# Moving the SBUF tiles of a TensorE-bound graph attention kernel to other addresses

## Chip, cores, metric

One Trainium2 chip, all 8 cores. Each core computes 16 of the 128 samples alone, with no traffic between cores. The time is the device time of the slowest core in microseconds (us), the median of several runs. The profile shows one further execution.

## What is computed

The input x is 128 x 128 x 384 (sample, node, feature) in float32, and adj is a 0/1 matrix of 128 x 128 for each sample. Two layers of attention over the graph, then a residual and a layer norm:

```
for l in range(2):
    m_left, m_right = h @ W_left[l].T, h @ W_right[l].T
    u_left, u_right = h @ m_left.T / sqrt(384), h @ m_right.T / sqrt(384)
    u = u_left * upper triangle of adj (with diagonal) + u_right * transposed strict upper triangle
    e = exp(u) * adj;  attention = e / (sum(e) + 1e-10)
    ctx = attention @ (h @ W_lin[l].T + b_lin[l])
    h = relu(layer_norm(ctx, a, b, eps=1e-3, ddof=1))
out = layernorm(x + h)
```

## The kernel before

The 16 samples of a core are four quads of 4 samples. A unit is one layer of one quad; there are 8 units, in the order (0,0), (0,1), (0,2), (1,0), (0,3), (1,1), (1,2), (1,3) as (layer, quad), and `u % 2` picks one of two buffers of each paired tile. The program is written out by hand: every engine has its own list of instructions, and they meet through semaphores.

Every float32 product is made of three matmuls: an operand is split into a high part, rounded to the type fp32r, and a low part, the rest. `three_passes` (lines 438 to 441) issues high x high, high x low and low x high into the same PSUM sum; each of the three has its own weight load. In `three_passes(out, a, b)` the a side is loaded as weights (128 columns of 4 bytes, so 512 bytes of each partition) and the b side is streamed (moving operand). The groups of matmuls of one unit on TensorE are:

- `sides`, 6 groups of 9 matmuls: weights from `ws_hi`, `ws_lo` (slices of 512 bytes), moving `h_hi`, `h_lo`, 512 columns of 4 bytes (256 columns in the last unit, which goes in halves).
- `linear`, 4 groups of 9: weights from `h_hi`, `h_lo`, moving `wl_hi`, `wl_lo`, 384 columns.
- `scores`, 4 groups of 9: weights from `h_hi`, `h_lo`, moving `g_hi`, `g_lo`, 256 columns.
- `context`, 4 groups of 3: weights from `p_hi`, `p_lo`, moving one row of `lin_hi`, `lin_lo`, that is HX = 386 columns: 384 features, a column of ones (for the sum of the attention) and a column of zeros. The four contexts of a unit stand between the `sides` groups of the next unit.

ScalarE writes each high part (`h_hi` line 607, `g_hi` 638, `lin_hi` 648, `p_hi` 666) and takes the context out of PSUM into a row of `y` (line 678). VectorE writes `g_lo` (816) and `p_lo` (865) and adds the bias into `lin32` (827). GpSimd writes `h_lo` (1168) and `lin_lo` (1173). Tiles in SBUF lie one behind the other in the order in which `sb(name, shape, dtype)` is called, each at the next multiple of 32 bytes; the first of the kernel's own tiles starts at byte 16512 of each partition. The tile `y` has rows of HX = 386 numbers, and so have the four `lin` tiles before the change. The raw weights of the start land in `z_t`, `x_res` and `y`, which are free then.

The line that reads the `lin` tiles on TensorE (in `context`):

```
o, ps, lins = ctx_bank(b)[:, 0:HX], (p_hi[s][:, b, :], p_lo[s][:, b, :]), (lin_hi[s][:, b, :], lin_lo[s][:, b, :])
```

Of the kernel before, what the change touches and what calls it, by code (L numbers as in the profile page):

```python
# [25 lines left out]
P = 128  # L26
QB = 4


def gnn_attention_resnorm_kernel(nc, x_nat, x0_t, x_t, adj_pair, w0_blocks, w1_side, w_lin_t, rows, cols, out):  # L30
    fp32, fp32r, bf16, i32 = mybir.dt.float32, mybir.dt.float32r, mybir.dt.bfloat16, mybir.dt.int32
    ALU, ACT = mybir.AluOpType, mybir.ActivationFunctionType

    B, S, H = x_nat.shape
    L = w_lin_t.shape[0]
    NQ = B // QB
    HC = H // P
# [3 lines left out]
    BW = 32  # L41
    NB = P // BW
    HX = H + 2
    NM = 3
    WARM_UP, WARM_BETWEEN = 10, 3
    assert S == P and L == 2 and B % QB == 0 and NQ >= 4 and H % P == 0 and QS == 512
# [18 lines left out]
    def quad(u):  # L65
        return UNITS[u][1]

    def is_unit(u, l=None):
        return 0 <= u < NU and (l is None or layer(u) == l)
# [21 lines left out]
    def path_count(u, b, gpsimd):  # L91

        return sum(by_gpsimd(v, c) == gpsimd for v in range(u + 1) if layer(v) == 1 for c in range(QB) if (v, c) <= (u, b))
# [43 lines left out]
    def soft_part_of(u, b):  # L137
        return next(i for i, bs in enumerate(soft_parts(u)) if b in bs)

    ctx = ExitStack()  # L140
    with ctx:
        def sb(name, shape, dt=fp32):
            return ctx.enter_context(nc.sbuf_tensor(name, shape, dt))
# [2 lines left out]
            return ctx.enter_context(nc.semaphore(name))  # L146


        ws_hi = sb("ws_hi", [P, L, 2, HC, H], fp32r)
        ws_lo = sb("ws_lo", [P, L, 2, HC, H], fp32r)  # L150
        wl_hi = sb("wl_hi", [P, L, HC, H], fp32r)
# [3 lines left out]
        row_tab = sb("row_tab", [P, 4, H])  # L155
        b_lin = [row_tab[:, 0, :], row_tab[:, 1, :]]
        a_row, b_row = row_tab[:, 2, :], row_tab[:, 3, :]
        col_tab = sb("col_tab", [P, 2, HC])
        use_right = sb("use_right", [P, QB, S], i32)
        exponents = sb("exponents", [P, 2, QB])  # L160
        warm = sb("warm", [P, 512], bf16)


        bias_hi, bias_lo = sb("bias_hi", [P, H], fp32r), sb("bias_lo", [P, H], fp32r)
        row_mean = sb("row_mean", [P, S], fp32r)


        def pair(name, shape, dt=fp32):
            return [sb(f"{name}{n}", shape, dt) for n in range(2)]

        h32 = pair("h32_", [P, HC, QS])
        h_hi, h_lo = pair("h_hi", [P, HC, QS], fp32r), pair("h_lo", [P, HC, QS], fp32r)
        lin_hi, lin_lo = pair("lin_hi", [P, QB, HX], fp32r), pair("lin_lo", [P, QB, HX], fp32r)
        p_hi, p_lo = pair("p_hi", [P, QB, S], fp32r), pair("p_lo", [P, QB, S], fp32r)
        y = pair("y", [P, QB, HX])
        stat, mv = pair("stat", [P, QB, 6]), pair("mv", [P, QB, 2])
        sd, eps_s, den, k_ln = (pair(n, [P, QB]) for n in ("sd", "eps_s", "den", "k_ln"))
        stat_o, mv_o = pair("stat_o", [P, QB, 6]), pair("mv_o", [P, QB, 2])
        var_o, rstd_o, nb_o = (pair(n, [P, QB]) for n in ("var_o", "rstd_o", "nb_o"))
        nb_ln = pair("nb_ln", [P, QB])  # L180


        g_hi = sb("g_hi", [P, HC, QB, 2 * S], fp32r)
        g_lo = sb("g_lo", [P, HC, QB, 2 * S], fp32r)
        lin32 = sb("lin32", [P, QB, H])
        masks = [sb(f"masks{n}", [P, 2, QS]) for n in range(NM)]
        adj_nat = sb("adj_nat", [P, QS])
        z_t = sb("z_t", [P, NB, HC, QB, BW])
        x_res = sb("x_res", [P, QB, H])

        ps_r = ctx.enter_context(nc.psum_tensor("ps_r", [P, RING, QB, S], fp32))
        ps_u = ctx.enter_context(nc.psum_tensor("ps_u", [P, QB, 2 * S], fp32))
# [24 lines left out]
        def ctx_bank(b):  # L217
            return ps_c[:, b % 2, :]
# [78 lines left out]
        def soft_count(u, i):  # L297

            return u + i + 1
# [42 lines left out]
        def _(sp):  # L342
# [10 lines left out]
            def load_x(u):  # L353
                if u >= 2:

                    sp.wait_ge(h_hi_done, HC * (u - 1))
                    wait_h_lo(sp, u - 2, HC - 1)
                sp.dma_start(h32[u % 2][:, :, :].rearrange("p c n -> p (c n)"), x_t[quad(u), :, :]).then_inc(xt_loaded[quad(u)], 16)

            def load_masks(q):  # L360
                if q >= 1:
                    sp.wait_ge(mask_done, q)
                if q >= NM:
                    sp.wait_ge(p_full_done, UNIT_OF[1, q - NM] + 1)
                sp.dma_start(masks[q % NM][:, 1, :], adj_pair[q, :, 1, :]).then_inc(adj_loaded, 16)
                sp.dma_start(adj_nat[:, :], adj_pair[q, :, 0, :]).then_inc(adj_loaded, 16)
# [13 lines left out]
            def move_blocks(u):  # L380

                v = UNIT_OF[1, quad(u)]
                sp.wait_ge(h_hi_done, HC * (v - 1))
                wait_h_lo(sp, v - 2, HC - 1)
                sp.wait_ge(turned, QB * (before(u, 0) + 1))
                for a in range(NB):
                    for f in range(NB):
                        sp.dma_start(h32_blocks(v)[BW * f:BW * (f + 1), a, :, :, :],
                                     z_t[BW * a:BW * (a + 1), f, :, :, :]).then_inc(z_moved, 16)
# [18 lines left out]
            for u in range(NU):  # L408
# [4 lines left out]
                if is_unit(u + 2, 0):  # L413
                    load_x(u + 2)
                if is_unit(u + 2, 0) and quad(u + 2) < NM:
                    load_masks(quad(u + 2))
                if is_unit(u - 1, 0):
                    move_blocks(u - 1)
                if is_unit(u + 1, 0) and quad(u + 1) >= NM:
                    load_masks(quad(u + 1))  # L420
# [16 lines left out]
        def _(pe):  # L437
            def three_passes(out_ap, a_hi, a_lo, b_hi, b_lo, first=True, last=True):
                pe.matmul(out_ap, a_hi, b_hi, start=first, stop=False)  # L439
                pe.matmul(out_ap, a_hi, b_lo, start=False, stop=False)  # L440
                return pe.matmul(out_ap, a_lo, b_hi, start=False, stop=last)  # L441
# [78 lines left out]
            def context(u, b):  # L520
                s = u % 2
                if u == 0 and b == 0:
                    pe.wait_ge(pads_done, 1)
                part = soft_count(u, soft_part_of(u, b))
                if u == LAST and b >= 2:
                    pe.wait_ge(act_z_done, path_count(u, b - 2, True))
                elif QB * u + b >= 2:
                    pe.wait_ge(y_done, QB * u + b - 1)
                o, ps, lins = ctx_bank(b)[:, 0:HX], (p_hi[s][:, b, :], p_lo[s][:, b, :]), (lin_hi[s][:, b, :], lin_lo[s][:, b, :])
                if (u, b) != (LAST - 1, 0) and u < LAST:  # L530
                    pe.wait_ge(p_lo_done, part)
                    pe.wait_ge(lin_lo_done, QB * u + b + 1)
                    three_passes(o, *ps, *lins).then_inc(ctx_done, 1)
                else:

                    pe.wait_ge(p_hi_done, part)
                    pe.wait_ge(lin_hi_done, QB * u + b + 1)
                    pe.matmul(o, ps[0], lins[0], start=True, stop=False)
                    if u == LAST and b >= 2:
                        pe.wait_ge(lin_lo_last_done, b - 1)  # L540
                    else:
                        pe.wait_ge(lin_lo_done, QB * u + b + 1)
                    pe.matmul(o, ps[0], lins[1], start=False, stop=False)
                    pe.wait_ge(p_lo_done, part)
                    pe.matmul(o, ps[1], lins[0], start=False, stop=True).then_inc(ctx_done, 1)
# [5 lines left out]
            for u in range(LAST):  # L551
                for k in groups(u):
                    sides(u, k)
                    for b in context_after(u - 1, k):
                        context(u - 1, b)
                linear(u, 0)
                linear(u, 1)
                for b in range(QB):
                    scores(u, b)
                linear(u, 2)  # L560
                linear(u, 3)
# [3 lines left out]
            sides(u, 0)  # L565
            sides(u, 1)
            context(v, 0)
            context(v, 1)
            sides(u, 2)
            context(v, 2)  # L570
# [221 lines left out]
        def _(dve):  # L792
# [202 lines left out]
            for n in range(2):  # L995
                nc.vector.memset(lin_hi[n][:, :, H:H + 1].bitcast(fp32), 1.0)
                nc.vector.memset(lin_hi[n][:, :, H + 1:HX].bitcast(fp32), 0.0)
                last = nc.vector.memset(lin_lo[n][:, :, H:HX].bitcast(fp32), 0.0)
            last.then_inc(pads_done, 1)
# [320 lines left out]
```

## Time and profile before

| what | us |
|---|---|
| three runs | 223.82, 225.23, 225.69 |
| median | 225.23 |
| the profiled execution, its own time | 225.17 |
| its span, from the first to the last instruction of the slowest core | 223.5 |
| spans of the eight cores | 221.3 to 223.5 |

The profiled execution took 1.67 us more than its span. Its own time is 0.06 us under the median of the runs. PE is TensorE's matmul, PEld its weight load, DVE is VectorE, ACT is ScalarE, POOL is GpSimd. A matmul's duration in the profile runs on after the next one has started, since they are pipelined; how fast TensorE gets on is read from the distance between the starts of two matmuls.

### The profile page before, as it was taken

What the parts mean: (1) busy time and instruction counts of PE and PEld (TensorE: products, weight loads), DVE (VectorE), ACT (ScalarE), POOL (GpSimd) and SP (SyncE); (2) the same over time, 40 slices, a digit from 0 to 9 for tenths busy, and PEclk for the clock granted to TensorE, in tenths of its full rate; (3) what the DMA queues carried; (4) which work ended last, traced back from release to release, by engine and by line L of the source; (5) the groups of instructions that cost most, each with busy time, mean ns of one, the idle gap of its engine ahead of it and who ended that gap; (6) DMA issues with size and microseconds to landing.
All of it is one profiled execution on the core that took longest, in us unless ns stands there. A gap on an engine that the chain in (4) does not pass through costs nothing.

```text
span 223.5 us, 3337 instructions; the slowest of 8 cores (221.3 to 223.5 us)
## 1 busy us (share of the span) xinstructions
PE 210.0 (94%) x1176; PEld 187.1 (84%) x1176; DVE 158.9 (71%) x366; ACT 112.1 (50%) x208; POOL 105.4 (47%) x113
## 2 busy tenths in 40 slices
PE   7899999999999999999999999999999999999810
PEld 2588998899888998899888997899888998999700
DVE  0647766469653886469688964669688987779994
ACT  3456554550547425540568218770478227753462
POOL 2007546354272713263229583264229654196872
PEclk9999999999999999999999999999999999999975
DMA  5996950200135003240223000900230044030033
GB/s 151 271 300 217 266 184 0 97 1 0 47 84 155 0 0 83 64 139 0 53 74 111 1 0 34 251 0 3 52 80 11 0 124 162 0 144 0 0 141 142
DMA packets 11265, 19.23 MB, mean 86 GB/s; under 512 B 1776, under 2 KB 8816, under 8 KB 11248
## 3 DMA queue, kind: packets, MB, share of 16 engines
q1 hardware_dynamic: 10960, 18.62, 27.5%
q10 hardware_dynamic: 288, 0.39, 0.7%
q8 instruction: 9, 0.15, 0.3%
q14 instruction: 8, 0.07, 0.1%
HBM read 12.72 MB, written 3.15 MB: 71 GB/s over the span
## 4 chain that ended last, share of the span: by engine, by line
PE 76%; DVE 12%; issue 4%; ACT 2%; POOL 2%; DMA 2%; POOLq 0%; DVEq 0%; ACTq 0%
PE ps_r L441 17%; PE ps_r L440 17%; PE ps_r L439 17%; PE ps_u L439 4%; PE ps_u L440 4%; PE ps_u L441 4%; PE ps_c L439 2%; PE ps_r L475 2%; PE ps_c L441 2%; PE ps_c L440 2%; PE ps_r L478 2%; PE ps_r L481 2%; DMA z_t<-w_blocks 2%; DVE y L955 2%; DVE stat_o L963 2%
## 5 line engine op out<-in xcount | busy, mean ns | idle before, releaser
L816 DVE TENSOR_TENSOR g_lo<-ps_r,g_hi 128x512 fp32r<-128x512 f32 (+1 forms) x54 | 33.5, 627 | 33.8 <-ACT g_hi L638 33.5
L1173 POOL TENSOR_TENSOR lin_lo<-lin,lin_hi 128x384 fp32r<-128x384 f32 x30 | 28.8, 972 | 53.2 <-ACT lin_hi L648 53.2
L441 PE MATMUL ps_r<-h_hi,ws_lo 128*128 128x512 f32 (+1 forms) x144 | 52.6, 365 | 0.0
L440 PE MATMUL ps_r<-h_lo,ws_hi 128*128 128x512 f32 (+1 forms) x144 | 52.6, 365 | 0.0
L439 PE MATMUL ps_r<-h_hi,ws_hi 128*128 128x512 f32 (+1 forms) x144 | 52.5, 364 | 0.0
L638 ACT ACTIVATE g_hi<-ps_r 128x512 fp32r<-128x512 f32 (+1 forms) x54 | 29.2, 547 | 27.6 <-PE ps_r L441 21.2
L1168 POOL TENSOR_TENSOR h_lo<-h,h_hi 128x512 fp32r<-128x512 f32 x21 | 29.3, 1407 | 20.8 <-ACT h_hi L607 20.8
L648 ACT ACTIVATE lin_hi<-lin 128x384 fp32r<-128x384 f32 x31 | 15.4, 522 | 36.1 <-DVE lin L827 36.1
L439 PE MATMUL ps_r<-wl_hi,h_hi 128*128 128x384 f32 x96 | 32.4, 337 | 0.0
L441 PE MATMUL ps_r<-wl_hi,h_lo 128*128 128x384 f32 x96 | 32.3, 337 | 0.0
L440 PE MATMUL ps_r<-wl_lo,h_hi 128*128 128x384 f32 x96 | 32.3, 336 | 0.0
L441 PEld LDWEIGHTS ps_r<-h_hi,ws_lo 128*128 128x128 f32 x144 | 27.1, 188 | 4.5
L439 PEld LDWEIGHTS ps_r<-h_hi,ws_hi 128*128 128x128 f32 x144 | 27.1, 188 | 3.7
L440 PEld LDWEIGHTS ps_r<-h_lo,ws_hi 128*128 128x128 f32 x144 | 27.1, 188 | 3.6
L439 PE MATMUL ps_u<-g_hi,h_hi 128*128 128x256 f32 x96 | 26.9, 281 | 0.1
L440 PE MATMUL ps_u<-g_lo,h_hi 128*128 128x256 f32 x96 | 26.7, 278 | 0.0
L441 PE MATMUL ps_u<-g_hi,h_lo 128*128 128x256 f32 x96 | 26.6, 277 | 0.0
L439 PEld LDWEIGHTS ps_u<-g_hi,h_hi 128*128 128x128 f32 x96 | 18.1, 188 | 0.4 <-DVE g_lo L816 0.3
L439 PEld LDWEIGHTS ps_r<-wl_hi,h_hi 128*128 128x128 f32 x96 | 18.0, 188 | 0.3 <-DVE wl_lo L808 0.3
L440 PEld LDWEIGHTS ps_r<-wl_lo,h_hi 128*128 128x128 f32 x96 | 18.0, 188 | 0.1
L441 PEld LDWEIGHTS ps_u<-g_hi,h_lo 128*128 128x128 f32 x96 | 18.0, 188 | 0.0
L440 PEld LDWEIGHTS ps_u<-g_lo,h_hi 128*128 128x128 f32 x96 | 18.0, 188 | 0.0
(99 smaller groups left out, 378.0 us busy)
## 6 DMA issues: line engine op xcount, KB each, us to landing
h<-z_t SPq DMA_DIRECT2D x64, 48.0 KB, 1.9
h<-x_t SPq DMA_DIRECT2D x3, 768.0 KB, 8.7
x_res<-x_nat SPq DMA_DIRECT2D x3, 768.0 KB, 6.0
out<-y SPq DMA_DIRECT2D x2, 768.0 KB, 4.4
y<-w_lin_t SPq DMA_DIRECT2D x2, 576.0 KB, 7.7
masks<-adj_pair SPq DMA_DIRECT2D x4, 256.0 KB, 3.9
adj_nat<-adj_pair SPq DMA_DIRECT2D x4, 256.0 KB, 4.9
h<-x_t SPq DMA_DIRECT2D x3, 256.0 KB, 5.9
```

Of the source, the lines that this page charges most:

```text
L439: pe.matmul(out_ap, a_hi, b_hi, start=first, stop=False)
L440: pe.matmul(out_ap, a_hi, b_lo, start=False, stop=False)
L441: return pe.matmul(out_ap, a_lo, b_hi, start=False, stop=last)
L475: pe.matmul(o, a_hi, b_hi, start=c == 0, stop=False)
L478: pe.matmul(o, a_lo, b_hi, start=False, stop=False)
L481: last = pe.matmul(o, a_hi, b_lo, start=False, stop=c == HC - 1)
L638: nc.scalar.activation(g_hi[:, m, bs.start:bs.stop, side * S:(side + 1) * S], group_bank(u, k, bs), ACT.Copy).then_inc(g_hi_done, 1)
L648: nc.scalar.activation(lin_hi[u % 2][:, b, 0:H], lin_sum(u, b), ACT.Copy).then_inc(lin_hi_done, 1)
L816: nc.vector.tensor_tensor(g_lo[at], group_bank(u, k, bs), g_hi[at].bitcast(fp32), ALU.subtract).then_inc(g_lo_done, 1)
L955: nc.vector.scalar_tensor_tensor(y[n][:, b, 0:H], context_of(u, b, slice(0, H)), 0.0, residual(u)[:, b, :], ALU.max, ALU.add).then_inc(res ...
L1168: nc.gpsimd.tensor_tensor(split_chunk(h_lo, u, c), h32_chunk(u, c), split_chunk(h_hi, u, c).bitcast(fp32), ALU.subtract).then_inc(h_lo_don ...
L1173: nc.gpsimd.tensor_tensor(lin_lo[u % 2][:, b, 0:H], lin32[:, b, :], lin_hi[u % 2][:, b, 0:H].bitcast(fp32), ALU.subtract).then_inc(lin_lo_ ...
```

## The change

It alters where tiles lie in SBUF, and nothing else. A filler tile `align` of 896 bytes stands first; the small tiles and those that are not read by TensorE go behind the big ones; `lin_hi` and `lin_lo` get rows of HS = 400 numbers (1600 bytes) in place of 386 (1544 bytes), of which the matmul still reads the first HX = 386; a second filler `align_lin` of 512 bytes stands before them.

```
+    HS = 400
+    ALIGN = 224
...
+        sb("align", [P, ALIGN])
         ws_hi = sb("ws_hi", [P, L, 2, HC, H], fp32r)
...
-        col_tab = sb("col_tab", [P, 2, HC])
-        use_right = sb("use_right", [P, QB, S], i32)
-        exponents = sb("exponents", [P, 2, QB])
-        warm = sb("warm", [P, 512], bf16)
-        bias_hi, bias_lo = sb("bias_hi", [P, H], fp32r), sb("bias_lo", [P, H], fp32r)
-        row_mean = sb("row_mean", [P, S], fp32r)
...
         h32 = pair("h32_", [P, HC, QS])
         h_hi, h_lo = pair("h_hi", [P, HC, QS], fp32r), pair("h_lo", [P, HC, QS], fp32r)
-        lin_hi, lin_lo = pair("lin_hi", [P, QB, HX], fp32r), pair("lin_lo", [P, QB, HX], fp32r)
         p_hi, p_lo = pair("p_hi", [P, QB, S], fp32r), pair("p_lo", [P, QB, S], fp32r)
-        y = pair("y", [P, QB, HX])
...
         x_res = sb("x_res", [P, QB, H])
+        use_right = sb("use_right", [P, QB, S], i32)
+        warm = sb("warm", [P, 512], bf16)
+        bias_hi, bias_lo = sb("bias_hi", [P, H], fp32r), sb("bias_lo", [P, H], fp32r)
+        row_mean = sb("row_mean", [P, S], fp32r)
+        sb("align_lin", [P, 128])
+        lin_hi, lin_lo = pair("lin_hi", [P, QB, HS], fp32r), pair("lin_lo", [P, QB, HS], fp32r)
+        y = pair("y", [P, QB, HX])
...
-                o, ps, lins = ctx_bank(b)[:, 0:HX], (p_hi[s][:, b, :], p_lo[s][:, b, :]), (lin_hi[s][:, b, :], lin_lo[s][:, b, :])
+                o, ps, lins = ctx_bank(b)[:, 0:HX], (p_hi[s][:, b, :], p_lo[s][:, b, :]), (lin_hi[s][:, b, 0:HX], lin_lo[s][:, b, 0:HX])
```

The order of the instructions on every engine and queue, their shapes and their waits are the same in both kernels; only the line numbers move by one. The start of each tile (bytes within a partition) and what is left of it by 1024:

| tile | before | rest by 1024 | after | rest by 1024 |
|---|---|---|---|---|
| ws_hi, ws_lo | 16512, 34944 | 128 | 17408, 35840 | 0 |
| wl_hi, wl_lo | 53376, 62592 | 128 | 54272, 63488 | 0 |
| h32, h_hi, h_lo (pairs) | 84672 to 115392 | 704 | 78848 to 109568 | 0 |
| p_hi, p_lo (pairs) | 146240 to 152384 | 832 | 115712 to 121856 | 0 |
| g_hi, g_lo | 167808, 180096 | 896 | 123904, 136192 | 0 |
| lin_hi (pair) | 121536, 127712 | 704, 736 | 188416, 194816 | 0, 256 |
| lin_lo (pair) | 133888, 140064 | 768, 800 | 201216, 207616 | 512, 768 |
| z_t, x_res | 212864, 219008 | 896, 896 | 168960, 175104 | 0, 0 |
| y (pair) | 154432, 160608 | 832, 864 | 214016, 220192 | 0, 32 |

Inside the tiles the slices that one matmul reads start 512, 1024, 1536 or 2048 bytes apart (1544 for the rows of `lin` before, 1600 after).

## Rows read from the trace of the kernel before

**Rows 1.** The page: busy time of the engines, and the chain that ended last.

```profile
PE 210.0 (94%) x1176; PEld 187.1 (84%) x1176; DVE 158.9 (71%) x366; ACT 112.1 (50%) x208; POOL 105.4 (47%) x113
...
PE 76%; DVE 12%; issue 4%; ACT 2%; POOL 2%; DMA 2%; POOLq 0%; DVEq 0%; ACTq 0%
```

**Rows 2.** Four stretches: window, length, busy us and count, clock granted, DMA.

```profile
0.00:11.50 11.50, 9.64 (x26) 4.44 (x27) 4.03 (x14) 4.41 (x7) 1.44 (x8) 1.00 0.76 213
11.50:168.00 156.50, 156.41 (x856) 141.10 (x855) 108.79 (x216) 78.84 (x142) 70.58 (x68) 1.00 0.28 82
168.00:189.00 21.00, 20.67 (x133) 19.30 (x133) 18.06 (x38) 11.23 (x22) 13.41 (x14) 1.00 0.25 78
189.00:223.50 34.50, 23.32 (x167) 22.28 (x165) 28.00 (x100) 17.64 (x39) 20.02 (x25) 0.87 0.19 69
```

**Rows 3.** Groups of matmuls from 11.5 to 168 us: columns streamed, count.

```profile
L441 PE MATMUL ps_r<-h_hi,ws_lo 128*128 128x512 f32 x102 | 40.2, 394 | 0.0
...
L439 PE MATMUL ps_r<-wl_hi,h_hi 128*128 128x384 f32 x72 | 24.3, 337 | 0.0
...
L439 PE MATMUL ps_u<-g_hi,h_hi 128*128 128x256 f32 x72 | 20.1, 279 | 0.0
...
L439 PE MATMUL ps_c<-lin_hi,p_hi 128*128 128x386 f32 x24 | 8.2, 342 | 0.1
...
L475 PE MATMUL ps_r<-h_hi,ws_hi 128*128 128x512 f32 x15 | 5.9, 394 | 0.0
```

**Rows 4.** Matmuls in order of time, the quick level: start, duration.

```profile
17.65 0.39 PE L475 MATMUL ps_r<-h_hi,ws_hi 128*128 128x512 f32 x1
...
21.77 0.44 PE L439 MATMUL ps_r<-wl_hi,h_hi 128*128 128x384 f32 x1
...
26.02 0.28 PE L439 MATMUL ps_u<-g_hi,h_hi 128*128 128x256 f32 x1
...
29.08 0.33 PE L439 MATMUL ps_r<-wl_hi,h_hi 128*128 128x384 f32 x1
...
32.20 0.39 PE L439 MATMUL ps_r<-h_hi,ws_hi 128*128 128x512 f32 x1
```

**Rows 5.** Matmuls in order of time, the slow level: start, duration.

```profile
115.34 0.40 PE L439 MATMUL ps_r<-h_hi,ws_hi 128*128 128x512 f32 x1
...
121.64 0.34 PE L439 MATMUL ps_r<-wl_hi,h_hi 128*128 128x384 f32 x1
...
124.82 0.28 PE L439 MATMUL ps_u<-g_hi,h_hi 128*128 128x256 f32 x1
126.02 0.28 PE L439 MATMUL ps_u<-g_hi,h_hi 128*128 128x256 f32 x1
...
129.20 0.34 PE L439 MATMUL ps_r<-wl_hi,h_hi 128*128 128x384 f32 x1
```

**Rows 6.** The context of rows 0 and 1 of `lin` in unit 0, order of time.

```profile
36.33 0.34 PE L439 MATMUL ps_c<-lin_hi,p_hi 128*128 128x386 f32 x1
36.50 0.34 PE L440 MATMUL ps_c<-lin_lo,p_hi 128*128 128x386 f32 x1
...
36.86 0.40 PE L439 MATMUL ps_r<-h_hi,ws_hi 128*128 128x512 f32 x1
...
38.95 0.34 PE L439 MATMUL ps_c<-lin_hi,p_hi 128*128 128x386 f32 x1
39.12 0.34 PE L440 MATMUL ps_c<-lin_lo,p_hi 128*128 128x386 f32 x1
...
39.48 0.40 PE L439 MATMUL ps_r<-h_hi,ws_hi 128*128 128x512 f32 x1
```

**Rows 7.** ScalarE takes contexts 0 and 1 into rows of `y`, order of time.

```profile
37.06 0.50 ACT L678 ACTIVATE y<-ps_c 128x385 f32<-128x385 f32 x1
39.68 0.49 ACT L678 ACTIVATE y<-ps_c 128x385 f32<-128x385 f32 x1
```

**Rows 8.** The chain at the start of the span: start, us, what.

```profile
0.80 4.29 DMA z_t<-w_blocks
```

More of the change, by code:

```diff
@@ L172, in gnn_attention_resnorm_kernel @@
         h_hi, h_lo = pair("h_hi", [P, HC, QS], fp32r), pair("h_lo", [P, HC, QS], fp32r)
-        lin_hi, lin_lo = pair("lin_hi", [P, QB, HX], fp32r), pair("lin_lo", [P, QB, HX], fp32r)
         p_hi, p_lo = pair("p_hi", [P, QB, S], fp32r), pair("p_lo", [P, QB, S], fp32r)
-        y = pair("y", [P, QB, HX])
[L176 to L180, printed above, removed]
         g_hi = sb("g_hi", [P, HC, QB, 2 * S], fp32r)
@@ L189, in gnn_attention_resnorm_kernel @@
         x_res = sb("x_res", [P, QB, H])
+        use_right = sb("use_right", [P, QB, S], i32)
[5 more added lines that the diff above has]
+        y = pair("y", [P, QB, HX])
+        stat, mv = pair("stat", [P, QB, 6]), pair("mv", [P, QB, 2])
+        sd, eps_s, den, k_ln = (pair(n, [P, QB]) for n in ("sd", "eps_s", "den", "k_ln"))
+        stat_o, mv_o = pair("stat_o", [P, QB, 6]), pair("mv_o", [P, QB, 2])
+        var_o, rstd_o, nb_o = (pair(n, [P, QB]) for n in ("var_o", "rstd_o", "nb_o"))
+        nb_ln = pair("nb_ln", [P, QB])
+        col_tab = sb("col_tab", [P, 2, HC])
+        exponents = sb("exponents", [P, 2, QB])
         ps_r = ctx.enter_context(nc.psum_tensor("ps_r", [P, RING, QB, S], fp32))
```

## The prediction

> **What bounds the kernel now.** I read the page first: TensorE is busy 94% of the span, and the chain of work that ended last is 76% TensorE [rows 1]. Busy time alone doesn't say that it is the bound, so next the stretches. From 11.5 to 168 us TensorE is busy 156.41 of 156.50 us, at a granted clock of 1.00, which is the 2.4 GHz level, while VectorE has 108.79 us of work there [rows 2]. So for 70% of the span the time is the number of matmuls times the distance between their starts. From 168 to 189 us TensorE is still busy 20.67 of 21.00 us. Behind 189 us it is busy only 23.32 of 34.50 us, with the granted clock at 0.87: there chains through VectorE, ScalarE and GpSimd set the end, and a quicker matmul gives little.
>
> Then the distances, which are all that an address can alter on TensorE. The counts from 11.5 to 168 us: the 512-column forms are three groups of 102 and three of 15 or 16, 352, of which two lie across the edges, so 350; 3 x 72 = 216 matmuls of 384 columns, 216 of 256 and 72 of 386 [rows 3]. Their starts stand at two levels. The quick one: 18 matmuls of 512 columns from 17.65 to 21.77 us are 4.12 us, 229 ns each; 27 of 256 columns from 26.02 to 29.08 are 3.06 us, 113 ns; 18 of 384 columns from 29.08 to 32.20 are 3.12 us, 173 ns [rows 4]. The slow one: 27 of 512 columns from 115.34 to 121.64 are 6.30 us, 233 ns; 18 of 384 columns from 121.64 to 124.82 are 3.18 us, 177 ns; 27 of 256 columns from 126.02 to 129.20 are 3.18 us, 118 ns [rows 5]. The three context matmuls take 36.86 - 36.33 = 0.53 us, 177 ns each [rows 6]. The same tiles at the same addresses stand at both levels.
>
> **What the change does, part by part.** It issues the same instructions in the same order with the same waits, so nothing is removed, added or moved in time by itself. Each part is a question of whether an operand is read or written quicker at its new address.
>
> Rows of `lin` at 1600 bytes. Before, rows 0 and 2 start at a multiple of 16 bytes (0 and 3088 bytes into the tile) and rows 1 and 3 start 8 bytes behind one (1544 and 4632). The trace has both: row 0 takes 36.86 - 36.33 = 0.53 us for its three matmuls, row 1 takes 39.48 - 38.95 = 0.53 us [rows 6]. I cost the new row length at 0. The Trainium skill, page "SBUF — State Buffer", section "Specifications", has lines of 16 bytes, and crossing to a new line pays. By it a row of 1544 bytes touches 97 lines from either start, so it too gives the new length nothing; the two equal rows agree.
>
> Tiles at multiples of 1024. Slices inside a tile already start 512, 1024, 1536 or 2048 bytes apart, so matmuls that share a tile differ in their rest by 1024, and if that counted, the distances in one run would fall into two classes. `wl_hi` is read at rests 128, 640 and 128 for its three chunks, and `h_hi` as weights at 704 and 192. Yet 18 such matmuls in a row fill 3.12 us at 173 ns, the best 384-column rate there is [rows 4]. So a rest by 1024 beyond a rest by 512 is worth 0. What the trace does not show is a tile at a rest of 0 by 512: before it is 128 for the side and linear weights, 192 for `h`, 384 for `g`, 320 for `p`. The nearest is `lin_lo0`, whose row 0 starts at a multiple of 256 bytes: the start behind it comes after 0.36 us for two matmuls (36.50 to 36.86), 180 ns each, beside 0.17 for the first, from a rest of 192 [rows 6]. No gain from a rounder address there, and I take 0 for this part as well. Its ends come from the rivals below: -7.4 us and +4.1 us.
>
> The levels. Something moves TensorE between the two levels, and after a change of addresses its order may fall out otherwise. All at the quick level: 350 x 229 + 216 x 173 + 216 x 113 + 72 x 177 = 80.2 + 37.4 + 24.4 + 12.7 = 154.7 us against 156.5, so 1.8 us less. All at the slow one: 81.6 + 38.2 + 25.5 + 12.7 = 158.0 us, 1.5 us more. The sum of the actual stretch holds a few short waits as well. I take 0, with -1.8 and +1.5 as ends.
>
> Other engines and DMA. ScalarE writes row 0 of `y`, at a multiple of 32 bytes, in 0.50 us and row 1, 8 bytes off one of 16, in 0.49 us [rows 7]; `y` keeps its row length. The first load lands in `z_t` after 4.29 us and heads the chain [rows 8]; its address goes from a rest of 896 to 0. The rows show only one of the two, so I bound it by a tenth of this row on either side, 0.4 us, an estimate, and take 0. Later DMAs lie beside 156 us in which TensorE has hardly a gap.
>
> The sum against the profiled execution: 225.17 + 0 + 0 + 0 + 0 = 225.2 us, which is also the median of the runs shown (225.23). The three runs lie within 0.8% of each other; about 1% is what a measurement of this kernel can tell from no change.
>
> **The rivals.**
>
> Faster: the time that a matmul takes beyond its columns is caused by the addresses. At 2.4 GHz a column is 0.417 ns if one goes in at each clock; from the rows, the step from 384 to 512 columns is (229 - 173) / 128 = 0.44 ns. 512 columns are then 213.3 ns, and 15.7 ns are left over; 384 leave 13.0, 256 leave 6.3, 386 leave 16.2 [rows 4, 6]. If every form came down to the smallest left-over seen, 6.3 ns, the stretch would be 350 x 219.6 + 216 x 166.3 + 216 x 113 + 72 x 167.1 = 76.9 + 35.9 + 24.4 + 12.0 = 149.2 us, 7.3 less; with about 0.1 us for the 384- and 386-column matmuls of the next 21 us that is 217.8 us. A third of it already is a gain of 1%. For it: the left-over is not the same for all forms, and the form with the least reads `g`, the tile whose rest by 256 is 128 and not 192. Against it: the two levels of each form at the same addresses, and the equal rates across rests 128 and 640. If all of the left-over went, the stretch would be 143.9 us and the time 212.5; nothing in the trace speaks for that. The Trainium skill, page "TensorE: Matmul & The Clock Gate", section "Back-to-back issue gap", gives N / 2.4 + 2.5 ns for an isolated warm matmul, 216 ns for 512 columns; an estimate by it is 146.0 us for the stretch and 214.7 us in all. This trace has 229, so it does not agree as it stands. The same section says that in a stream of weight load and matmul pairs both set the spacing, and by that an address would give nothing.
>
> Slower: weight load and stream now start at the same place. Before, the stream of `sides` starts at a rest of 192 by 512 and its weights at 128, and in `scores` it is 384 against 192; the next weight load runs beside the stream. After, both rests are 0 everywhere but in `lin`. If equal rests make the two reads meet, each matmul gains the step that lies between the levels, 4 ns for 512, 384 and 386 columns and 5 for 256: 350 x 4 + 216 x 4 + 216 x 5 + 72 x 4 = 3.6 us in the stretch and 133 x 4 = 0.5 us more by 189 us, so 4.1, or 229.3 us. It decides the sign from 2.3 us on, some 2.3 ns for each of the 989 matmuls to 189 us. For it: a level that costs 4 ns exists, and doesn't come from the instructions. Against it: the rests of `linear`, 128 and 192, are as close as those of `sides`, and both have both levels.
>
> Less than its title: after the change only the first of the four `lin` tiles starts at a rest of 0 by 1024; the others have 256, 512 and 768. If only exact multiples counted, context would gain on one tile in four, 18 of 72 matmuls, at most 18 x 16 ns = 0.3 us. This changes no chance.
>
> Cleaner levels: the slow level follows contexts (unit 0, which has none before it, runs at the quick one [rows 4]). If it was the odd start of rows 1 and 3 that threw TensorE off its step, all goes to the quick level: -1.8 us, 223.4 us, still within 1%. Against it: row 0 starts at a multiple of 64 bytes, and the nine side matmuls behind its context still take 2.09 us (36.86 to 38.95), 232 ns each [rows 6].
>
> **How the numbers follow.** No change by address, with levels falling as before: 0.52, 225.2 us, its own range 223.7 to 226.9. Cleaner levels: 0.12, 223.4. Left-over reduced: 0.20, 217.8 at full size and 222.9 at a third. Reads that meet: 0.16, 229.3. Faster by over 1% is then 0.75 of the third (0.15), a third of the second, which lies 0.8% under the time before (0.04), and a tail of the first (0.03): 0.22. Slower is 0.8 of the fourth (0.13) and a tail of the first (0.01): 0.14. Within 1% is the rest, 0.64. The range goes from 219.5 (about two thirds of the left-over rival lie above) to 228.7; outside are some 0.07 below and 0.08 above.
>
> **What would show it.** Right: from 11.5 us on, runs of 27 matmuls of 512 columns still at 229 or 233 ns, 384 columns at 173 or 177, 256 at 113 or 118, the context triple at 0.53 us, TensorE busy 155 to 158 us there, first load about 4.3 us. Wrong on the faster side: 512 columns under 225 ns in a steady run, or 384 under 170. Wrong on the slower side: steady runs over 235 ns, or a weight load that TensorE waits for. The part on rows of `lin` is wrong if the context triple falls under 0.51 us; the one on the levels is wrong if contexts no longer leave slow runs behind them.

## The result and the profile after

The changed kernel took 226.18 us (median of 19 runs, 224.65 to 226.83) beside 225.27 us for the kernel before (19 runs, 223.82 to 225.90): a ratio of 1.0041, 95% interval 1.0023 to 1.0059. That is 0.9 us slower, within the 1% that was forecast as "no change", but clearly not zero. The forecast of no effect at all was wrong, and the steps behind it were more wrong than the size tells: two effects of opposite sign partly cancel.

The page after, the lines that answer to [rows 1]:

```profile
PE 210.5 (94%) x1176; PEld 188.3 (84%) x1176; DVE 157.9 (70%) x366; ACT 112.2 (50%) x208; POOL 108.3 (48%) x113
...
PE 81%; DVE 9%; issue 3%; DMA 2%; ACT 2%; POOL 1%; POOLq 0%; DVEq 0%; ACTq 0%
```

The first two stretches after, with the columns of [rows 2]:

```profile
0.00:11.50 11.50, 9.09 (x23) 4.01 (x24) 4.02 (x14) 4.41 (x7) 1.44 (x8) 1.00 0.77 215
11.50:168.00 156.50, 156.26 (x855) 141.57 (x854) 107.30 (x213) 77.99 (x141) 72.04 (x67) 1.00 0.27 81
...
```

On this view little has happened: TensorE still fills 156.26 of 156.50 us at the full clock, only everything is a little later (three matmuls fewer have run by 11.5 us, four fewer by 168 us). A stretch of fixed length hides a change of rate when the engine is always busy. The starts of matmuls show it. The changed kernel in order of time, start and duration, at the ends of steady runs:

```profile
14.09 0.39 PE L474 MATMUL ps_r<-h_hi,ws_hi 128*128 128x512 f32 x1
...
22.25 0.33 PE L438 MATMUL ps_r<-wl_hi,h_hi 128*128 128x384 f32 x1
...
26.46 0.28 PE L438 MATMUL ps_u<-g_hi,h_hi 128*128 128x256 f32 x1
...
29.70 0.34 PE L438 MATMUL ps_r<-wl_hi,h_hi 128*128 128x384 f32 x1
...
116.13 0.40 PE L438 MATMUL ps_r<-h_hi,ws_hi 128*128 128x512 f32 x1
...
122.27 0.33 PE L438 MATMUL ps_r<-wl_hi,h_hi 128*128 128x384 f32 x1
```

From 14.09 to 22.25 us stand 36 matmuls of 512 columns: 227 ns each, where [rows 4] had 229. From 26.46 to 29.70 stand 27 of 256 columns: 120 ns each, where [rows 4] had 113. From 116.13 to 122.27 stand the 27 matmuls of 512 columns that ran at 233 ns before [rows 5]: 6.14 us, 227 ns each, and the slow level is gone from this run. So sides got quicker and scores slower.

To see how much each width gives, I added up all distances between starts from matmul 28 to matmul 970 of the program (counted from 0; 28 lies in unit 0 behind the start, 970 is the first of the last unit), as a mean over the eight cores of one profiled execution. Distances far over their width's are put down as waits. In us, with ns for one in brackets:

```
columns, count     before          after           difference
512, x365          84.06 (230.3)   83.33 (228.3)   -0.73
384, x252          44.02 (174.7)   43.82 (173.9)   -0.20
386, x71           12.62 (177.8)   12.46 (175.5)   -0.16
256, x248          28.35 (114.3)   29.65 (119.6)   +1.30
waits, x6           1.55            1.94           +0.39
sum               170.60          171.20           +0.60
```

Behind matmul 970 come another 29.47 us before and 29.82 us after, up to the start of the last matmul: +0.35. Together +0.95, about the measured 0.9. The start is left out of this sum, since it scatters from core to core: matmul 28 starts 10.4 to 12.2 us into the span before and 10.4 to 12.7 us after, and in both profiles the slowest core is the one on which it starts last.

Most of the +0.39 us of waits has a place. After the 27 matmuls of sides that lost their slow level (6.30 us before, 6.14 after, twice in the span) come linear and then scores, and in the scores TensorE has to wait for VectorE's `g_lo`. The step between two matmuls there went from about 0.15 to about 0.31 us, both times, in the mean of the cores. The weight load that waited, after the change:

```profile
126.31 0.19 PEld L438 LDWEIGHTS ps_u<-g_hi,h_hi 128*128 128x128 f32 x1 [0.23 <-DVE g_lo L815]
```

So the 0.16 us that sides gained ahead of it came back as a wait: at these two places VectorE set the pace, and not the distances on TensorE.

One thing off TensorE moved too. GpSimd's subtraction that writes `lin_lo` took 972 ns before and 1067 ns after in the mean of the slowest core, 1023 and 1081 ns over all eight. By rows of `lin` it is plainer. Rows 2 and 3 of one unit before, then row 3 after:

```profile
35.53 1.01 POOL L1173 TENSOR_TENSOR lin_lo<-lin,lin_hi 128x384 fp32r<-128x384 f32 x1 [3.51 <-ACT lin_hi L648]
36.51 0.86 POOL L1173 TENSOR_TENSOR lin_lo<-lin,lin_hi 128x384 fp32r<-128x384 f32 x1
```

```profile
36.24 1.03 POOL L1172 TENSOR_TENSOR lin_lo<-lin,lin_hi 128x384 fp32r<-128x384 f32 x1
```

Before, rows 1 and 3, which start 8 bytes off a multiple of 16, took 0.86 us and rows 0 and 2 took 1.01 us (medians). After, all four start at a multiple of 16 and take 1.02 us. So the odd start of rows 1 and 3 was the quick one, and the change took it away.

### The profile page after: what moved, and what is told of

The parts are those of the page before. It is cut to its first block, busy times and chain, and to the rows that moved or that the text cites. A ratio compares the mean times of both kernels' runs of the same rounds, so it can differ in the third digit from the quotient of the medians.

```text
span 224.5 us, 3337 instructions; the slowest of 8 cores (222.1 to 224.5 us)
## 1 busy us (share of the span) xinstructions
PE 210.5 (94%) x1176; PEld 188.3 (84%) x1176; DVE 157.9 (70%) x366; ACT 112.2 (50%) x208; POOL 108.3 (48%) x113
## 4 chain that ended last, share of the span: by engine, by line
PE 81%; DVE 9%; issue 3%; DMA 2%; ACT 2%; POOL 1%; POOLq 0%; DVEq 0%; ACTq 0%
PE ps_r L438 18%; PE ps_r L439 18%; PE ps_r L440 18%; PE ps_u L438 5%; PE ps_u L440 4%; PE ps_u L439 4%; PE ps_c L438 2%; DMA z_t<-w_blocks 2%; PE ps_r L474 2%; PE ps_c L439 2%; PE ps_c L440 2%; PE ps_r L477 2%; PE ps_r L480 2%; DVE y L940 1%; DVE stat_o L962 1%
## 5 line engine op out<-in xcount | busy, mean ns | idle before, releaser
L1172 POOL TENSOR_TENSOR lin_lo<-lin,lin_hi 128x384 fp32r<-128x384 f32 x30 | 31.6, 1067 | 52.0 <-ACT lin_hi L647 52.0
L440 PE MATMUL ps_u<-g_hi,h_lo 128*128 128x256 f32 x96 | 27.1, 283 | 0.0
```

The source lines that it names most:

```text
L1172: nc.gpsimd.tensor_tensor(lin_lo[u % 2][:, b, 0:H], lin32[:, b, :], lin_hi[u % 2][:, b, 0:H].bitcast(fp32), ALU.subtract).then_inc(lin_lo_ ...
```

## The experiments

In what follows the *lie* of a matmul is the start of its stream minus the start of its weights, and what is left of that by 256 bytes. Before, it is 64 in sides, 192 in linear and 192 in scores; after, it is 0 in all three. All ratios are to the kernel before on the same chip, with their 95% intervals.

**All tiles moved together.** The absolute starts change, the lies don't.

```
-        sb("align", [P, ALIGN])
```

> The changed kernel with its first filler tile taken out, so that every big tile starts 896 bytes earlier, at a rest of 128 by 1024, and the distances between tiles stay as they are. Theory A (what counts is how stream and weights lie to each other): all distances as in the changed kernel, 120 ns in scores, 227 ns in sides, 173 ns in linear, time within 0.2% of its 226.2 us. Theory B (the absolute start counts): scores leave 120 ns and sides leave 227 ns, towards the 113 and 229 of before; time 224 to 225.5 us.

Measured: 1.0058 (1.0025 to 1.0091), the changed kernel's 1.0041 being inside the interval. From matmul 28 to 970 it took 171.21 us, as after (171.20), with the same means: 228.3 ns for 512 columns, 173.9 for 384, 119.6 for 256. Starts at a rest of 128 or of 0 by 1024 are the same to TensorE. Theory B falls.

**g alone moved by 192 bytes.** In the changed kernel, so that scores get their lie of before back.

```
+        sb("shift_g", [P, 48])
         g_hi = sb("g_hi", ...); g_lo = sb("g_lo", ...)
+        sb("back_g", [P, 208])
```

> The changed kernel with g_hi and g_lo moved alone by 192 bytes (rest 192 by 1024), everything else where the change put it. In the kernel before, g lay 192 bytes by 512 behind the weights h, and scores ran at 113 ns. Theory A: scores go from 120 back to 113 ns, sides stay at 227 and linear at 173 ns, so 288 matmuls save 7 ns each, 2.0 us at most, 1.7 on the path: 224.5 us, under both kernels. Theory B (the gain of before came from the rest 384 by 512 of g itself): scores stay at 117 to 120 ns and the time near 226 us.

Measured: 0.9989 (0.9961 to 1.0017), 225.12 us. Scores of unit 0 in this kernel, first and behind the last of 27:

```profile
26.44 0.28 PE L440 MATMUL ps_u<-g_hi,h_hi 128*128 128x256 f32 x1
...
29.50 0.34 PE L440 MATMUL ps_r<-wl_hi,h_hi 128*128 128x384 f32 x1
```

3.06 us for 27 is 113 ns again. Matmul 28 to 970 went from 171.20 to 169.93 us; 256 columns gave 1.48 of it, waits took back 0.18. Theory A held, though the time stayed 0.6 us above the 224.5 expected.

**g alone at its old rest of 896 by 1024.** Its lie is then 128, not 192.

```
+        sb("shift_g", [P, 224])
         g_hi = sb("g_hi", ...); g_lo = sb("g_lo", ...)
+        sb("back_g", [P, 32])
```

> The changed kernel with g_hi and g_lo moved alone to a rest of 896 by 1024, where they started before, the weights h staying at rest 0 or 512. Theory A: the lie to the weights is now 384 by 512 and was 192, so the distance need not be 113 ns; nothing in the traces tells it, 113 to 120 ns. Theory B: 113 ns, time 224.5 us.

Measured: 1.0027 (0.9997 to 1.0058); 256 columns took 118.7 ns. The old place of `g` doesn't bring the 113 ns back, the old lie does.

**A map with nothing else running.** The kernel leaves out the whole computation and writes zeros.

```
for w, n, m in RUNS:            # weights' start, columns, stream's start
    for rep in range(3):
        for c in range(3):
            matmul(o, w_hi[w], m_hi[m]); matmul(o, w_hi[w], m_lo[m]); matmul(o, w_lo[w], m_hi[m])
```

> A kernel that leaves out the whole computation and writes zeros. TensorE alone runs 27 three-pass matmuls for each start of the stream from 0 to 960 bytes in steps of 64, with 256, 384 and 512 columns and weights at rest 0, and with 256 and 512 columns and weights at rest 128. Theory A: distances differ with the stream's start, 256 columns 120 ns at 0 and 113 ns at 192, and the series with weights at 128 is the same series moved by 128 bytes. Theory B: the two series are equal at equal stream starts. Rival C (the distances come from the traffic of the other engines, which the new places change): all starts give one distance for each width, since no other engine works here.

Runs of 27 matmuls with 256 columns, in order of time: the first two rows bound the run at start 0, the last two the run at start 192:

```profile
12.64 0.28 PE L80 MATMUL ps<-m_hi,w_hi 128*128 128x256 f32 x1
...
15.88 0.28 PE L80 MATMUL ps<-m_hi,w_hi 128*128 128x256 f32 x1
...
22.27 0.28 PE L80 MATMUL ps<-m_hi,w_hi 128*128 128x256 f32 x1
...
25.35 0.28 PE L80 MATMUL ps<-m_hi,w_hi 128*128 128x256 f32 x1
```

3.24 us for 27 is 120 ns; 3.08 us is 114 ns, and 113 once the run has settled. Settled distances (mean of the last 18 of each run, median over cores), in ns:

```
lie        0       64      128     192
256 cols   120.0   117.7   118.8   113.2
384 cols   173.2   173.1   176.3   176.9
512 cols   226.8   228.9   232.3   233.2
```

The row repeats to 0.2 ns at starts 256, 512 and 768 bytes further on. With the weights at 128 the series moved by 128 bytes. So the difference of the two starts is what counts, with a period of 256 bytes. The best lie for 512 columns (0) is the worst for 256. Rival C falls: no other engine worked, the DMAs that write the zeros had ended by 20 us, and the distances of the changed kernel stand in the table. Of the kernel before it has 113 and 229 ns; its 173 ns for linear at lie 192 is a second level of that lie, which the run with two in turn shows further down. Theory A held.

**The kernel before with 64 bytes ahead of the weights.** The least edit that brings sides and linear to lie 0 and keeps scores at 192 (`ws` and `wl` move by 64 bytes, all that follows by 256).

```
+        sb("shift_w", [P, 16])
         ws_hi = ...; ws_lo = ...; wl_hi = ...; wl_lo = ...
+        sb("back_w", [P, 48])
```

> The kernel before with two fillers: 64 bytes ahead of ws_hi and 192 bytes behind wl_lo, so that the side and linear weight tiles move by 64 bytes and all later tiles by 256. The lie of stream to weights by 256 is then 0 in sides and linear (64 and 192 before) and stays 192 in scores; the rows of lin stay at 1544 bytes. Theory A (the lie by 256 bytes, as the map shows): sides 227 ns, linear 173 ns, scores 113 ns; 28th to 970th matmul 169.6 to 170.0 us against 170.7 before, and 0.4 to 0.6% faster than before in all, 224.2 us. Theory D (the gain needs the 1024 grid): distances as before, time as before.

Measured: 0.9992 (0.9968 to 1.0017), 225.07 us; 512 columns 228.6 ns, 384 173.9, 256 113.8, matmul 28 to 970 in 170.09 us. The distances came near what theory A said (512 columns at 228.6 in the mean of all and not 227), and they gave 0.5 us to matmul 970. Behind it the profile has 29.74 us instead of 29.47. The 0.4 to 0.6% expected lie outside the interval; whether 0.2% is left can't be told at this noise. Theory D falls (nothing here lies on a grid of 1024).

**The changed kernel with rows of 1544 bytes.**

```
-    HS = 400
+    HS = 386
```

> The changed kernel with rows of lin back at 1544 bytes, the order and fillers of the change kept. GpSimd's lin_lo subtraction took 972 ns before and 1067 ns after. Theory E (the row length is the cause): it returns to about 970 ns here, and the last 50 us lose 0.3 us: 225.8 to 226.1 us. Rival F (the place of lin32 or of the lin tiles as a whole is the cause): it stays near 1067 ns. TensorE's distances stay at 227, 173 and 120 ns by theory A.

Measured: 1.0058 (1.0032 to 1.0085), 226.18 us, 28 to 970 in 171.22 us. Row 3 of the first unit on GpSimd, which took 1.03 us after the change:

```profile
36.19 0.87 POOL L1172 TENSOR_TENSOR lin_lo<-lin,lin_hi 128x384 fp32r<-128x384 f32 x1
```

Rows 1 and 3 are back at 0.86 us, rows 0 and 2 stay at 1.02, and the mean is 998 ns on the slowest core, 1014 over all eight; yet there is no gain in time. Theory E held for GpSimd and rival F falls; the 0.3 us expected in the last part did not show in the time. It also says what the row length costs in the changed kernel: nothing that can be measured.

**The kernel before with rows of 1600 bytes alone.**

```
-        lin_hi, lin_lo = pair("lin_hi", [P, QB, HX], fp32r), ...
+        lin_hi, lin_lo = pair("lin_hi", [P, QB, HS], fp32r), ...
+        sb("back_lin", [P, 32])
```

> The kernel before with nothing but the rows of lin at 1600 bytes and a filler of 128 bytes behind them, so that all other lies by 256 stay. Theory E: GpSimd's subtraction goes from 972 to about 1067 ns and the time up by 0.0 to 0.4 us (225.3 to 225.8). Rival F: it stays at 972 ns. Contexts may go from 178 to 176 ns, 96 of them, 0.2 us; sides, linear and scores keep 230, 174.8 and 114 ns.

Measured: 1.0039 (1.0013 to 1.0064), 226.06 us: a whole 0.4%, more than I expected. GpSimd took 1074 ns, so theory E held there. But the time went elsewhere. Scores of unit 1 in this kernel, at lie 192 as before, 27 matmuls between the two rows:

```profile
51.21 0.28 PE L441 MATMUL ps_u<-g_hi,h_hi 128*128 128x256 f32 x1
...
54.39 0.34 PE L441 MATMUL ps_r<-wl_hi,h_hi 128*128 128x384 f32 x1
```

3.18 us, 118 ns each, where the kernel before has 113. Over all, 256 columns went from 114.3 to 116.5 ns (+0.54 us) and waits from 1.55 to 2.04 us; 386 columns gained 0.17 us and 512 columns 0.24. In unit 0, ahead of the first context, scores still take 113.9 ns, as before; from unit 1 on they take 117.8. My expectation that scores would keep 114 ns was wrong: with rows of 1600 bytes what follows the contexts falls into a second level that lie 192 has.

**A finer map.** The whole computation is left out, zeros are written.

```
WEIGHTS = [(0, 256), (0, 384), (0, 386), (0, 512)]
STREAMS = list(range(0, 256, 16)) + [8]
```

> A kernel that leaves out the whole computation and writes zeros. TensorE runs 27 three-pass matmuls for each start of the stream from 0 to 240 bytes in steps of 16, and 8, with 256, 384, 386 and 512 columns, weights at rest 0. Theory A in its coarse form (only the 64-byte step counts): starts within one step of 64 give one distance, and it is as in the first map. Rival (a start inside a step shifts the stream against the weights in time): distances change with each 16 bytes, and there may be starts better than those of the first map.

Steps of 16 bytes do give other distances, the rival's side: at 16, 32 and 48 bytes 512 columns take 231.5, 233.3 and 233.6 ns beside 226.9 at 0, and 8 bytes take 233.5. For 256 columns 112 bytes give 113.1, and 384 columns are at about 173 for 0, 32, 64, 80, 112, 160 and 224. And 256 columns at lie 192 took 117.7 ns here, where the first map had 113.2: the same run, the other level, in two kernels that differ in what ran before it.

**Two matmuls in turn, and what ran before.** The whole computation is left out, zeros are written.

```
for n, wa, ma, wb, mb, times in PAIRS + SAME + HISTORY:
    for i in range(times):      # A: weights at wa, stream at ma; B: wb, mb; in turn
```

> A kernel that leaves out the whole computation and writes zeros. Part one: two matmuls A and B take turns, each with weights of its own. In one series each stream lies at rest 0 to its own weights by 256 and at 64, 128 or 192 to the other's; in the other series the reverse. Theory G (the weight load of the next matmul runs beside the stream, and these two disturb each other): the distance follows the lie to the other's weights, so the second series with lie 0 to the next weights gives 120 ns at 256 and 227 ns at 512 columns in the mean of A and B. Theory H (the lie of a stream to its own weights counts): the first series gives 120 and 227 ns. Part two: runs of 18 matmuls of 256 columns at lie 192, of 512 at 64 and of 384 at 192, each behind 8 or 9 matmuls of another width or lie. Theory J (the level is carried over from what ran before): the same run settles at 113 ns behind some and at 118 behind others, 229 or 233 for 512, 173 or 177 for 384. Rival K (the level comes from other engines' traffic or waits): one level for each, whatever stands before.

Part one, with own lie 0 and 64, 128 or 192 between the start of one and the other: 256 columns took 116.4, 116.9 and 116.9 ns, 512 columns 232.1, 236.8 and 231.4. In reverse, lie 0 to the next weights: 116.4, 116.5, 119.6 and 231.5, 230.0, 233.3. Neither series gives 120 and 227, so theories G and H both fall as I put them; only when every stream and every weight tile have one lie do the numbers of the map appear.

Part two settles the levels. Matmuls with 256 columns at lie 192, 18 in a row, behind 8 at lie 0 (the first pair of rows) and behind 8 at lie 64 (the second):

```profile
139.56 0.29 PE L83 MATMUL ps<-m_hi,w_hi 128*128 128x256 f32 x1
...
141.62 0.28 PE L83 MATMUL ps<-m_hi,w_hi 128*128 128x256 f32 x1
...
145.68 0.28 PE L83 MATMUL ps<-m_hi,w_hi 128*128 128x256 f32 x1
...
147.80 0.28 PE L83 MATMUL ps<-m_hi,w_hi 128*128 128x256 f32 x1
```

2.06 us against 2.12 us for the same 18 instructions; the second half of each run stands at 113.1 and at 117.7 ns. Of the 16 runs of this kind 8 settled at 113 and 8 at 118: behind 384 columns always at 113, behind 512 always at 118, behind 386 columns at 113 after 8 of them and at 118 after 9. 512 columns at lie 64 settled at 233 behind 256 columns at lie 0 and at 229 behind all others; 384 columns at lie 192 settled at 173, at 177 or at a mean of 175. Theory J held: the level is inherited, and with no other engine at work rival K falls.

**The harmful part alone.** The kernel before with g moved by 64 bytes, scores at lie 0.

```
+        sb("shift_g", [P, 16])
         g_hi = sb("g_hi", ...); g_lo = sb("g_lo", ...)
+        sb("back_g", [P, 48])
```

> The kernel before with g_hi and g_lo moved by 64 bytes alone, so that in scores the lie of stream to weights by 256 goes from 192 to 0, the part of the change that costs. Theory A: scores 119.6 instead of 114.3 ns, 28th to 970th matmul 171.9 against 170.7 us (+1.3), in all 226.5 to 226.9 us, 0.5 to 0.7% slower. Rival (the cost needs the 1024 grid): no change.

Measured: 1.0087 (1.0055 to 1.0118), 227.67 us, well over what I expected. Scores took 119.5 ns (+1.28 us), but 384 columns went from 174.7 to 176.6 ns (+0.49 us) and 512 columns from 230.3 to 231.4 (+0.42 us), though nothing of theirs had moved. Linear behind the scores of unit 0, then the sides of unit 1, 18 matmuls each:

```profile
30.17 0.34 PE L441 MATMUL ps_r<-wl_hi,h_hi 128*128 128x384 f32 x1
...
33.36 0.40 PE L441 MATMUL ps_r<-h_hi,ws_hi 128*128 128x512 f32 x1
...
37.56 0.33 PE L441 MATMUL ps_c<-lin_hi,p_hi 128*128 128x386 f32 x1
```

3.19 us is 177 ns, where [rows 4] has 173; 4.20 us is 233 ns, where the kernel before has 229.5 in this place. The scores hand the slow level on.

**The helpful part alone.** The kernel before with ws_hi and ws_lo moved by 64 bytes, sides at lie 0.

```
+        sb("shift_w", [P, 16])
         ws_hi = ...; ws_lo = ...
+        sb("back_w", [P, 48])
```

> The kernel before with ws_hi and ws_lo moved by 64 bytes alone, so that in sides the lie goes from 64 to 0 and all others stay. Theory A: sides 228.3 instead of 230.3 ns, -0.7 us; linear and scores as before or one level off, since the levels are carried over (scores 113 or 118 ns, up to +1.0 us). 28th to 970th matmul 169.9 to 171.0 us; in all 224.5 to 225.6 us.

Measured: 0.9995 (0.9973 to 1.0017), 225.50 us. 512 columns fell to 228.4 ns; counted with the waits, 28 to 970 took 170.54 us against 170.60. The gain of sides is real on TensorE (0.7 us, with one matmul fewer in the count) and goes into waits, which rose from 1.55 to 2.39 us (some 0.25 of it is the matmul that the count lacks), and into 384 and 256 columns (+0.2 us).

**g at a lie of 112 bytes.** In the changed kernel.

```
+        sb("shift_g", [P, 24])
-        g_hi = sb("g_hi", [P, HC, QB, 2 * S], fp32r)
+        g_hi = sb("g_hi", [P, 4 + HC * QB * 2 * S], fp32r)[:, 4:].rearrange("p (c b s) -> p c b s", c=HC, b=QB)
...
```

> The changed kernel with g_hi and g_lo at a lie of 112 bytes to the weights h, the start at which the fine map shows 113.1 ns without a second level. Theory A: scores 113.1 to 113.6 ns, all other distances as in the changed kernel, 28th to 970th matmul 169.8 to 170.0 us, in all 224.6 to 225.2 us, 0.1 to 0.3% under the time before. Rival (16-byte starts cost ScalarE or VectorE, which write g): g_hi and g_lo take longer than 594 and 689 ns.

Measured: 0.9999 (0.9976 to 1.0023), 225.57 us; 256 columns 114.5 ns and not 113.1 to 113.6, 28 to 970 in 170.27 us. The map's steady value is not reached in the kernel, and by the distances 192 stays the better place (113.6 ns in the run above). ScalarE and VectorE wrote g in 595 and 689 ns, as before, so the rival falls.

No version beats the kernel before beyond its interval. The two that put each width at its better lie, 225.12 and 225.07 us, beat the changed one by about 0.5%, by their ratios.

## Why the prediction was wrong

- **The bound.** Right in the main: TensorE fills the stretch from 11.5 to 168 us in both profiles, and its distances set the time. It left out that VectorE is close behind: at the two waits for `g_lo` a quicker TensorE gains nothing, and most of the 0.39 us of added waits stands there.
- **Rows of `lin` at 1600 bytes, cost 0.** Right, within the noise, for the change as it was made; wrong as a rule. In the changed kernel rows of 1544 bytes are no faster (1.0058). In the kernel before the same edit alone costs 0.4%. The comparison of rows 0 and 1 in [rows 6] was read as proof that the start of a row has no effect; they do take the same time within one context, but the contexts leave another level to what follows, which is 0.54 us of scores there; 0.5 us of waits came on top. After the change the triple took 0.51 us for row 0 (36.95 to 37.46 us) and 0.53 for row 1.
- **Tiles at multiples of 1024, cost 0.** This is the step that failed. I asked what each tile's own start does. The true part of it: a rest by 1024 beyond one by 512 is worth nothing, as argued from the equal chunks; it is even so beyond 256. The false part: that the one operand found at a multiple of 256, `lin_lo0`, stands for all. The 0.36 us read there also cover a second matmul that reads `lin_hi`. The start of a tile means nothing by itself; the run with all tiles moved shows that. What counts is where the stream starts to its weights, by 256 bytes. In place of 0 the runs showed +1.30 us for the 248 matmuls of 256 columns, whose lie went from 192 to 0, and -0.93 us for those of 512 and 384 columns, up to matmul 970. Putting `g` alone back at lie 192 takes 1.27 us away again. The trace of before held a hint that the prediction doesn't use: 256-column matmuls ran at 113 ns in most scores and at 118 in the sides of the last unit, with lies of 192 and 64, and the map gives 113 against 118 for these. It was no more than a hint, since scores stand at 118 too in [rows 5].
- **That the time stayed within 1%.** In part luck: the forecast had no term for either effect, and they are of opposite sign. With the lie of scores alone at 0 the kernel before takes 0.9% more.
- **The levels.** Right that they exist and that the same addresses stand at both. Wrong in taking them as apart from the addresses: at lie 0 no steady run of 512 or 384 columns was found at the slow level (after the change 27 matmuls of 512 columns take 6.14 us where they took 6.30, which in its two places is 0.31 of the 0.73 us gained). "Cleaner levels" was so the better rival for its half: it came true for sides and linear, but not because of the rows of `lin`, since it stays with rows of 1544 bytes.
- **The rival "weight load and stream now start at the same place".** It named the right quantity, the rests to each other, and gave the wrong sign for most: equal rests cost 256 columns 7 ns (113 to 120, not 5), and gained 2 to 6 ns for 512 columns. I turned it down because the rests in `linear`, 128 and 192, are as close as those in `sides`; closeness isn't the measure. They are the same two rests with stream and weights swapped, and so lies of 192 and of 64.
- **The rival "left-over reduced".** What spoke for it was misread: the rest by 256 is 128 not only for `g` but also for `wl`, the stream of linear, whose 384 columns leave 13.0 ns and not 6.3. And it was wrong in size: the smallest distance of 512 columns in any place is 227 ns, not 220. The map bounds it: the left-over of 13.5 ns at the best lie goes away with no placement tried.
- **Other engines, cost 0.** No run shows a cost in the time, but it holds only by where the work lies. GpSimd, which I did not look at by rows, got slower by 0.16 us in rows 1 and 3. The one subtraction into `lin_lo` on the chain behind 168 us is of row 2 and takes 1.03 us in both. ScalarE took 594 ns before and 595 after for `g_hi`. The first load took 4.84 us on the slowest core, where 4.3 was forecast; on the eight cores ScalarE starts on what it brought 4.5 to 5.5 us into the span before and 4.3 to 5.7 after, so nothing points at its address.
- **What was to show it.** "256 at 113 or 118" failed at 120; "512 at 229 or 233" failed at 227. The triple at 0.51 us touched the bound set for rows of `lin` and did not pass it. The bounds set for a wrong step, under 225 or over 235 ns at 512 columns and none at 256, were too wide to notice effects of 2 ns on 365 and 5 ns on 248 matmuls.

Two things stay open. The 0.35 us behind matmul 970: all versions that were moved have 0.1 to 0.35 us there, from one execution each, with rows 1 and 3 quick or slow on GpSimd, while the cores of the kernel before lie 0.6 us apart by themselves, and no run tells the cause. And what in TensorE makes the lie count: that weight load and stream disturb each other is only argued; the experiment with two in turn spoke for neither simple form.

## What to carry to other kernels

Where TensorE is always busy, compare the distances between starts for each width, not busy time: an effect of 2 ns is invisible in every share of busy time, and on the 365 matmuls here it was worth 0.7 us. Then look at what TensorE waits for behind a run that got quicker: where VectorE is close behind, the gain comes back as a wait. Rounding all tiles to a common grid is no neutral tidying: it puts stream and weights at the same rest for all matmuls, which was best for 512 columns and worst for 256. Before such an edit, run a map of the distances by start of stream and weights in a kernel of its own, and then let one tile move at a time, because what one group of matmuls does is handed on to the next.

## What the runs showed of the hardware that was not expected

- The distance between matmuls of this type, each with its own weight load, depends on the stream's start minus the weights' start by 256 bytes: 113.2 to 120.0 ns for 256 columns, 173.1 to 176.9 for 384 and 226.8 to 233.2 for 512, in steps of 64 bytes; in steps of 16 there are further values, up to 234.6 ns. It is the same on all eight cores to 1 ns.
- The same run of matmuls can settle at either of two rates (113 or 118, 173 or 177, 229 or 233 ns), and which one is set by the matmuls before it, down to whether 8 or 9 stood there.
- GpSimd's float32 subtraction of 384 columns took 0.86 us in the median for rows of `lin` that start 8 bytes off a multiple of 16, and 1.01 to 1.02 us for rows that start at one, in all traces of the whole kernel, with either length of row. `lin_hi` (read) and `lin_lo` (written) shift together, so no run tells which of the two counts.
- Quicker side matmuls (27 in 6.14 us and not 6.30) gained nothing where scores then waited for `g_lo`: the step there grew from about 0.15 to about 0.31 us.
